# Chunk 0's experts by batch halves in fp32, and three wide operations moved from GpSimd to VectorE

**Profile.** How to read it: one execution, slowest core, us unless ns; L and a number is a source line. 1 busy time by engine, 2 the same in 40 slices (tenths; PEclk the granted TensorE clock), 3 DMA queues, 4 the chain that set the end, 5 groups by cost and what they waited for, 6 DMA issues and landing times.

```text
span 160.6 us, 4030 instructions
## 1 busy us (share of the span) xinstructions
PE 152.4 (95%) x1233; PEld 147.8 (92%) x1233; DVE 113.5 (71%) x486; ACT 98.5 (61%) x247; POOL 64.8 (40%) x163
## 2 busy tenths in 40 slices
PE   7988999999999999999999999999999999999970
PEld 7967678999999999999999999999999999999970
DVE  2589689789879848974799469845897486566451
ACT  3133875955883998558947793779365945842420
POOL 7307854406818781426060705451425407003002
PEclk9999999999999999999999999999999999999999
DMA  3439910000000000000010001010000010100101
GB/s 83 125 80 327 288 36 0 0 0 8 0 2 4 0 0 14 25 0 0 2 37 0 2 6 33 0 37 0 0 0 6 2 33 4 33 0 0 39 0 33
DMA packets 8453, 5.05 MB, mean 31 GB/s; under 512 B 1640, under 2 KB 7920, under 8 KB 8432
## 3 DMA queue, kind: packets, MB, share of 16 engines
q1 hardware_dynamic: 8224, 4.73, 10.5%
q10 hardware_dynamic: 144, 0.07, 0.1%
q0 software_dynamic: 64, 0.00, 0.0%
HBM read 3.74 MB, written 1.05 MB: 30 GB/s over the span
## 4 chain that ended last, share of the span: by engine, by line
PE 87%; DVE 5%; POOL 3%; issue 2%; POOLq 1%; DVEq 0%
PE D L762 35%; PE Z L748 8%; PE Z L750 8%; PE Z L749 8%; PE KR L593 7%; PE AT L593 5%; PE QK L593 3%; PE D L597 3%; PE TV L593 2%; PE Z L739 1%; PE Z L740 1%; PE Z L743 1%; PE AT L590 1%; POOL rstd L259 1%; DVE csum L914 1%
## 5 line engine op out<-in xcount | busy, mean ns | idle before, releaser
L762 PE MATMUL D<-w_sb,hid 128*128 128x128 f32 x504 | 66.1, 276 | 0.0
L762 PEld LDWEIGHTS D<-w_sb,hid 128*128 128x128 f32 x504 | 61.6, 191 | 0.3
L553 ACT ACTIVATE hid<-Z 128x512 f32<-128x512 f32 x64 | 37.9, 594 | 32.2 <-PE D L762 25.0
L1078 DVE SCALAR_TENSOR_TENSOR res<-D,gates,res 128x128 f32<-128x128 f32 x126 | 38.3, 345 | 20.7 <-PE D L762 19.3
L748 PE MATMUL Z<-x_hi,w_hi 128*128 128x256 f32 x112 | 36.7, 328 | 0.0
L750 PE MATMUL Z<-x_hi,w_lo 128*128 128x256 f32 x112 | 31.5, 281 | 0.0
L749 PE MATMUL Z<-x_lo,w_hi 128*128 128x256 f32 x112 | 31.5, 281 | 0.0
L259 POOL TENSOR_TENSOR rstd<-var_eps,neg_half 128x2 f32<-128x2 f32 (+1 forms) x32 | 25.0, 781 | 3.6 <-POOL var_eps L293 1.6
L293 POOL TENSOR_SCALAR var_eps<-moments 128x2 f32<-128x2 f32 x36 | 7.1, 198 | 37.5 <-DVE moments L816 26.6
L749 PEld LDWEIGHTS Z<-x_lo,w_hi 128*128 128x128 f32 x112 | 21.3, 190 | 0.2
L748 PEld LDWEIGHTS Z<-x_hi,w_hi 128*128 128x128 f32 x112 | 21.2, 189 | 0.3
(11 more groups left out here) (132 smaller groups left out, 260.5 us busy)
## 6 DMA issues: line engine op xcount, KB each, us to landing
x_rows<-in_L_attn_x SPq DMA_DIRECT2D x8, 128.0 KB, 3.0
w_sb<-in_L_ffn_w SPq DMA_DIRECT2D x1, 1024.0 KB, 6.4
out<-res SPq DMA_DIRECT2D x7, 128.0 KB, 1.8
att_w<-in_L_ffn_in_proj_w SPq DMA_DIRECT2D x1, 192.0 KB
mix_w<-in_L_attn_Wk SPq DMA_DIRECT2D x1, 64.0 KB, 2.2
mix_w<-in_L_attn_Wv SPq DMA_DIRECT2D x1, 64.0 KB, 2.3
mix_w<-in_L_attn_Wr SPq DMA_DIRECT2D x1, 64.0 KB, 2.2
mix_w<-in_L_attn_Wo SPq DMA_DIRECT2D x1, 64.0 KB, 2.2
```

What stands on the lines that cost most here:

```text
L553: nc.scalar.activation(hid[:, k % HG, :, :].rearrange("p t n -> p (t n)"), Z[k % 2][:, :], ACT.Gelu).then_inc(hid_set, 1)
L762: last = nc.tensor.matmul(D[k % 2][:, b * P:(b + 1) * P], hid[:, k % HG, t, b * P:(b + 1) * P], w2_sb[:, e, t, :], start=(t == 0), stop=(t ...
L1078: last = dve.scalar_tensor_tensor(out=res[:, c, b, :], in0=D[k % 2][:, b * P:(b + 1) * P], scalar=gates[:, c, b, e:e + 1], in1=res[:, c, b ...
```

**Starting point.**

| what | value |
|---|---|
| time, median of 3 runs | 162.32 us (162.09 to 162.35) |
| profiled execution | 162.35 us, span 160.6 us |
| TensorE busy | 152.4 us, 95% of the span; granted clock 1.00 |
| VectorE busy | 113.5 us, 71% |
| ScalarE busy | 98.5 us, 61% |
| GpSimd busy | 64.8 us, 40% |
| GpSimd, mean of one: wkv_in, res, xb (128x256) | 739, 726, 758 ns |
| filler products (D from ones) | 66 records, 11.1 us busy |

**Reference program.**

```python
# layer 1: RWKV-like mixing over T = 1024
xn = layernorm(x) * gamma + beta
k, v, r = xn @ Wk.T, xn @ Wv.T, xn @ Wr.T
kv = k * v
csum = cumsum(kv * sigmoid(time_decay) ** t, axis=1)          # along T
wkv = sigmoid(time_first) * kv + sigmoid(time_decay) * shifted(csum)
x = layernorm(x + (sigmoid(r) * wkv) @ Wo.T)
# layer 2: causal attention over the first axis (2 positions!), 16 heads of 8; then 8 experts, top 2
hn = layernorm(x) * ln1_w + ln1_b
x1 = x + attention(hn) @ out_proj_w.T + out_proj_b
hn2 = layernorm(x1) * ln2_w + ln2_b
gates = top2(softmax(hn2 @ router_w.T))                        # 8 experts, F = 256
y = sum over e of gates[e] * (gelu(hn2 @ w1[e]) @ w2[e])       # all 8 experts are computed
out = layernorm(x1 + y)
```

**Modification.** Chunk 0 is worked in two halves, batch 0 and then batch 1. Its normalisation, transposition, logits, routing and gates are done per half, its x1 is made from u directly (x1_terms, x1_first), and its 8 experts become 16 steps with the plain fp32 w1 on 128 columns; there is no x_hi or x_lo for it. Steps are numbered anew: 16 half steps, then up(16) to up(71) for chunks 1 to 7 as before. wkv_ins, xb_rows and res_rows run on VectorE in all chunks (xb_rows no longer in chunk 0). The order of the lists of all engines is changed with it, and the calls of keep_busy go from 33 to 24.

```diff
+            def x1_terms(b):
+                dve.wait_ge(shift_set[1], 1)
+                dve.wait_ge(att_b_set, 1)
+                dve.wait_ge(o_first_made, 1)
+                dve.scalar_tensor_tensor(out=x1_term[:, b, :], in0=Z[1][:, 0:P], scalar=shift[:, 1, 0, 1, b:b + 1],
+                                         in1=att_b_rows[:, :], op0=ALU.add, op1=ALU.add).then_inc(x1_term_set, 1)
...
+            def up_half(s):
+                e, b = s % E, s // E
+                if s == 0:
+                    pe.wait_ge(ld_w1, 16)
+                    pe.wait_ge(x1_begun, 1)
+                wait(pe, hid_set, s - 1)
+                pe.wait_ge(hn2T_half_set, b + 1)
+                for t in range(FT):
+                    last = project(Z[s % 2][:, t * P:(t + 1) * P], w1_sb[:, e, t * P:(t + 1) * P], hn2T[:, 0, b * P:(b + 1) * P])
+                last.then_inc(z_made, 1)
+
+            def down_half(s):
+                e = s % E
...
+                pe.wait_ge(hid_set, s + 1)
+                wait(pe, y_set, s - 1)
+                for t in range(FT):
+                    last = nc.tensor.matmul(D[s % 2][:, 0:P], hid[:, s % HG, t, 0:P], w2_sb[:, e, t, :], start=(t == 0),
+                                            stop=(t == FT - 1))
+                last.then_inc(down_done, 1)
...
+            def add_half(s):
+                e, b = s % E, s // E
+                dve.wait_ge(down_done, s + 1)
+                if e == 0:
+                    dve.wait_ge(res_set, 1)
+                    dve.wait_ge(gates_set, b + 1)
...
             begin_busy(10); turn_mix_weights(); turn_xn(0); keep_busy(2); make_k(0); make_v(0); turn_att_weights()
-            make_r(0); turn_rout_weights(); fold_value_out(); keep_busy(5); make_mix(0); fold_att_bias()
-            keep_busy(7); turn_xn(1); keep_busy(1); turn_hn(0); make_k(1); make_v(1); make_qo(0); make_kv(0)
-            keep_busy(1); make_score(0); make_r(1); turn_xn(2); make_att(0); keep_busy(5); make_v(2); keep_busy(2)
-            make_mix(1); turn_hn2(0); make_k(2); make_logits(0); make_r(2); up(0); up(1); turn_xn(3); up(2); up(3)
+            make_r(0); turn_rout_weights(); fold_value_out(); keep_busy(5); turn_xn(1); make_mix(0); fold_att_bias()
+            make_v(1); make_k(1); keep_busy(1); make_r(1); keep_busy(2); turn_hn_first(0); keep_busy(1)
+            make_o_first(); turn_hn_first(1); keep_busy(1); make_q_first(); make_kv(0); make_mix(1); make_score(0)
+            keep_busy(2); turn_hn2_half(0); make_att(0); make_logits(0); up_half(0); up_half(1); up_half(2)
+            down_half(0); up_half(3); up_half(4); turn_hn2_half(1); down_half(1); up_half(5); make_logits(1)
+            up_half(6); turn_hn(1); down_half(2); up_half(7); down_half(3); down_half(4); make_qo(1); make_kv(1)
...
-            wkv_ins(1); negate_mean0(3); shift0(3); res_rows(0); rstd2(0); variance1(1); rstd1(1); negate_mean1(1)
...
+            def wkv_ins(c):
...
+                dve.tensor_tensor(wkv_in[:, c % R], kv[:, c % R],
+                                   decay_tab[:, c * TB:(c + 1) * TB].rearrange("p (o t) -> p o t", o=1).to_broadcast([P, B, TB]),
+                                   ALU.mult).then_inc(wkv_in_set, 1)
...
+            att_bias_rows(); kv_product(1); wkv_ins(1); hn_first(0); scan(1); hn_first(1); wkv_sum(1); x1_terms(0)
+            x1_first(0); hd_cols(0); stats2_of(0, 0); mix_gated(1); moments2_of(0, 0); variance2_half(0)
+            qk_product(0); x1_terms(1); x1_first(1); u_sum(1); hn2_half(0); pv_product(0); stats1(1); hn2T_half(0)
+            x1_end(0); stats2_of(0, 1); moments2_of(0, 1); moments1(1); route_top(0); variance2_half(1); res_rows(0)
+            stats0(2); soft_rec(0); soft_exp(0); route_mark(0); soft_sum(0); hn2_half(1); soft_kept(0)
+            soft_inverse(0); gates_of(0); moments0(2); add_half(0); hn2T_half(1); add_half(1); low_w1(0); low_w1(1)
```

More of the change, by code:

```diff
@@ L29, in build @@
     HG = 4
+    STEPS = (NC + 1) * E
     R = 2
@@ L154, in build @@
         z_made, hid_set, down_done, y_set = sem("z_made"), sem("hid_set"), sem("down_done"), sem("y_set")
-        rstd1_both, hn_first_set, wkv_in0_set, xn_first_set, hn2_first_set = (
-            sem(n) for n in ("rstd1_both", "hn_first_set", "wkv_in0_set", "xn_first_set", "hn2_first_set"))
+        rstd1_both, hn_first_set, wkv_in0_set, xn_first_set = (
+            sem(n) for n in ("rstd1_both", "hn_first_set", "wkv_in0_set", "xn_first_set"))
         neg_mean_set = [sem(f"neg_mean_set{n}") for n in range(4)]
         shift_set = [sem(f"shift_set{n}") for n in range(4)]
-        var_first = [sem(f"var_first{n}") for n in range(3)]
+        var_first = [sem(f"var_first{n}") for n in range(2)]
+        hn_turned_first = [sem(f"hn_turned_first{b}") for b in range(B)]
+        hnT_first_set = [sem(f"hnT_first_set{b}") for b in range(B)]
+        o_first_made, x1_term_set, x1_first_set, hn2_half_set, hn2T_half_set = (
+            sem(n) for n in ("o_first_made", "x1_term_set", "x1_first_set", "hn2_half_set", "hn2T_half_set"))
+        var2_half = [sem(f"var2_half{b}") for b in range(B)]
+        rstd2_half_set = [sem(f"rstd2_half_set{b}") for b in range(B)]
+        hn2_turned_half = [sem(f"hn2_turned_half{b}") for b in range(B)]
         k_made, r_made, q_made, o_made, kdvd_made = (sem(n) for n in ("k_made", "r_made", "q_made", "o_made", "kdvd_made"))
@@ L162, in build @@
         ln2_moments = [sem(f"ln2_moments{b}") for b in range(B)]
-        xnT_first_set, hn2T_first_set, var1_second_set = (
-            sem(n) for n in ("xnT_first_set", "hn2T_first_set", "var1_second_set"))
-        hn2_turned_first = sem("hn2_turned_first")
+        xnT_first_set, var1_second_set = sem("xnT_first_set"), sem("var1_second_set")
         last_set = sem("last_set")
@@ L253, in to_rstd @@
             def to_rstd(c, n, kinds=1):
-                if c == 0 and n < 3:
+                if c == 0 and n < 2:
                     pool.wait_ge(consts_set, 2)
@@ L310, in variance2 @@
                 pool.wait_ge(ln2_moments[1], c + 1)
-                wait(pool, ln_rstd[2], c + 1 - R)
+                wait(pool, ln_rstd[2], c - R)
                 variance(c, 2, 1.0, EPS).then_inc(ln_var[2], 1)
@@ L363, in shift3 @@
                 shift_one(c, 3, c + 1)
[L365 to L386, removed]
@@ L490, in xp_rows, with hnT_first @@
                 last.then_inc(xp_set, 1)
+            def hnT_first(b):
+                act.wait_ge(ld_cols, 7 * 16)
+                act.wait_ge(hn_turned_first[b], 1)
+                affine(hnT[:, 0, 2 * b, :], (Z[0], QK)[b][:, 0:TB], LN1W, LN1B).then_inc(hnT_first_set[b], 1)
             def hnT_cols(c):
-                if c == 0:
-                    act.wait_ge(ld_cols, 7 * 16)
-                act.wait_ge(hn_turned, c + 1)
+                assert c > 0
+                act.wait_ge(hn_turned, c)
                 wait(act, o_made, c + 1 - R)
@@ L513, in hn2T_cols @@
                 assert c > 0
-                act.wait_ge(hn2_turned, c + 1)
-                wait(act, x_lo_set, c + 1 - R)
-                wait(act, logits_made, c + 1 - R)
+                act.wait_ge(hn2_turned, c)
+                wait(act, x_lo_set, c - R)
+                wait(act, logits_made, c + 2 - R)
+                if c == R:
+                    act.wait_ge(z_made, 2 * E)
                 affine(hn2T[:, c % R, :], AT[:, 0:N], LN2W, LN2B).then_inc(hn2T_set, 1)
-            def high_x_first():
-                act.wait_ge(hn2_turned_first, 1)
-                affine(x_hi[:, 0, :], D[0][:, 0:N], LN2W, LN2B).then_inc(x_hi_set, 1)
             def high_x(c):
@@ L526, in high_x, with logits_copy, route_tanh @@
                 nc.scalar.copy(x_hi[:, c, :], hn2T[:, c % R, :]).then_inc(x_hi_set, 1)
-            def logits_copy(c):
-                act.wait_ge(logits_made, c + 1)
-                nc.scalar.activation(lg[:, c].rearrange("p b e -> p (b e)"), AT[:, 0:B * E], ACT.Identity,
+            def logits_copy(r):
+                c, b0, b1 = routed(r)
+                act.wait_ge(logits_made, r + 1)
+                at = (D[0] if r == 0 else AT)[:, b0 * E:b1 * E]
+                nc.scalar.activation(lg[:, c, b0:b1].rearrange("p b e -> p (b e)"), at, ACT.Identity,
                                      scale=0.5).then_inc(logits_set, 1)
-            def route_tanh(c):
-                act.wait_ge(top_set, c + 1)
-                for b in range(B):
+            def route_tanh(r):
+                c, b0, b1 = routed(r)
+                act.wait_ge(top_set, r + 1)
+                for b in range(b0, b1):
                     last = nc.scalar.activation(l_tanh[:, c, b, :], lg[:, c, b, :], ACT.Tanh, bias=top[:, c, b, 0:1],
@@ L538, in route_tanh, with route_best, soft_den, gelu_half @@
                 last.then_inc(l_tanh_set, 1)
-            def route_best(c):
-                if c == 0:
+            def route_best(r):
+                c, b0, b1 = routed(r)
+                if r == 0:
                     act.wait_ge(best_cleared, 1)
```

(182 more changed lines are left out.)

299 lines of the change are left out of this document (150 added, 149 removed).

**Outcome.** Run time went up by 1.3%.

The changed kernel takes 164.06 us (median of 4 runs, 163.39 to 164.22) against 162.2 us before (median of 4 runs, 161.77 to 162.35). The ratio is 1.0128, with a 95% interval of 1.0107 to 1.0150: 1.9 us slower. Forecast were 161.4 us and a range of 159.4 to 163.4 us.

A forecast was written before the change was run, and what follows sets the result against it. TensorE was taken to bound the kernel, never without work from 26.05 to about 155 us. Terms -2.0 - 0.2 + 1.4 = -0.8 us, with waits about unchanged, gave 161.4 us, range 159.4 to 163.4.

The forecast's parts named there:

- Early start: Chunk 0's batch 0 skips attention: first half product at about 22 us, some 4 us earlier, most of it not gain.
- The filler: Filler on TensorE: 33 calls become 24, so 18 of 66 records go, 2.0 us saved.
- The fp32 halves: Chunk 0's expert products on TensorE: two fp32 halves replace each split product, 8 x 0.18 = 1.4 us more.
- a transposition that is no longer doubled: On TensorE: one doubled transposition goes, 0.2 us saved.
- The waits: TensorE waiting on VectorE: nearly full in chunk 0, later 1.2 us per 17 us chunk fits; about as much waiting as today.
- The way to the other side: Chunk 0: VectorE's order fills, third half product's gates late, TensorE stands 2 us more, 163.7 us; chance of slower 0.27.

**Why the prediction was wrong.**

**Early start: right.** The first expert product was forecast at about 22 us and came at 21.58 us. That most of this is not gain was right too: of 3.6 us won, 1.9 us of products only moved behind the start.

**The filler: right in size by luck, wrong in reason.** 2.0 us were booked for 18 records of filler (products of ones that nobody reads) that go away. With nine filler calls taken out of the kernel before, and nothing else, the ratio was 1.0011 (0.9989 to 1.0033), and with nine put back into the changed kernel 1.0110 against 1.0128: filler stands in waiting time, and its going saves nothing that these runs can show. What saves about as much (3.6 - 1.9 = 1.7 us) is the shorter chain to the first expert.

**The fp32 halves: right.** Forecast as 1.4 us more, less 0.2 us for a transposition that is no longer doubled; the products of the whole kernel without the filler rose from 137.1 to 138.3 us, by 1.2 us.

**The waits: wrong, and this is the step that failed.** "About as much waiting of TensorE as today", and that 1.2 us more per chunk "fits" into VectorE, was argued from VectorE's busy share. Measured, TensorE's waits behind the first expert product rose from 1.4 to 3.8 us. These 2.4 us turn a gain of 0.5 us into a loss of 1.9 us, and they are the main cause. Two things make such waits, as runs show: the wide operations on VectorE (decays, bias rows and result sums, 128x256 each) and the new order of the lists. With the three operations moved to VectorE in the kernel before, and no halves, TensorE's waits rose from 1.4 to 3.4 us and the time by 1.24%, as much as the whole change (1.28%), though mostly at other products than in the changed kernel. With one place of VectorE's, ScalarE's and TensorE's list each changed in the changed kernel, and all work kept, 0.9 us of the waits went (162.78 us, ratio 1.0051).

**Why idle time on VectorE did not help.** In each chunk (128 of the 1024 positions) VectorE's list carries two chains in one order: the mixing (kv, decays, scan, wkv, mixed) and the attention (qk, x1, pv, end of x1, statistics). On GpSimd the decays and bias rows ran beside them; on VectorE they stand ahead of one of the two. In the changed kernel chunk 4's decays and scan (0.46 and 0.78 us) hold the end of chunk 3's x1 from about 64.1 to 65.02 us, and TensorE stands for 0.7 us around 69 us; in the kernel before, that scan stood behind the end of x1. One of the three changes of place put it back there. But with the wide operations alone moved, putting the decays behind pv and the bias rows forward only moved the waits to the mixing product (164.42 us, ratio 1.0155). Busy time is not the measure: with the wide operations of chunks 2 to 7 back on GpSimd VectorE fell from 120.4 to 115.3 us, TensorE's waits rose to 5.8 us, and the time to 165.77 us; among other things VectorE's scans now waited 3.8 us for decays from GpSimd, in an order made for VectorE.

**The way to the other side.** The prediction named it: VectorE's fixed order fills up, TensorE stands 2 us more, 163.7 us. The size was nearly right (2.4 us measured), though 2 us on the forecast 161.4 us make 163.4 us, and the other 0.3 us have no term. The place was not right, so the near hit is luck: up to 45 us, with chunk 0's gates, the waits grew by only 0.5 us; 1.6 us came at 60 to 72 and 107 to 124 us, where VectorE was 79 and 74% busy.

The Trainium skill, page "GPSIMD Engine Reference", section "4.1 Engine selection", says to put elementwise work on VectorE, since GpSimd takes about twice as long for two inputs. The trace agrees for one operation, with a factor of 1.7 (739 against 425 ns); the time of the kernel went the other way, by 1.24% with these operations alone moved.

Open: how the 1.5 us of new waits that the three changes of place leave divide between the wide operations and the regenerated lists, and what the halves would bring with lists of their own and the wide operations on GpSimd.

**What to carry to other kernels.**

Before moving work to a faster engine, look at which steps behind it in that engine's list feed the bottleneck, and add the operation's time to their chain; a free share of 29% said nothing about that here. When the bottleneck never stops, an earlier start is worth only the waiting that it removes, and taking filler out of that waiting brought nothing. An assignment of work to engines and the order of the lists belong together: moving the wide operations in lists made for the other assignment cost about 1% in either direction (1.0124 towards VectorE; 1.0241 against 1.0128 back to GpSimd).

**What the runs showed of the hardware.**

TensorE's full clock came at different times in different executions, and that moved all that follows by up to some 0.8 us. Up to some 13 us the kernel before and the one with nine filler calls less have the same list for TensorE. In the profiled execution of the first the four transpositions at 5.47 us take 1.06 us; in that of the second they come at 5.19 us and take 0.60 us:

```profile
5.47 1.06 PE L590 MATMUL Z<-ident,mix_w 128*128 128x128 f32 x4
```

```profile
5.19 0.60 PE L590 MATMUL Z<-ident,mix_w 128*128 128x128 f32 x4
```

The first entry of the granted clock in the two traces, at the higher level (2.4 GHz), is at 7.22 and at 4.86 us, and the first expert product comes at 26.05 and at 25.23 us. Ahead of that entry the windows view prints 1.00 as well, for want of one. The spread does not need the filler: 16 executions of the kernel before alone have spans of 159.8 to 160.6 us. The changed kernel's profiled execution started like the second one:

```profile
5.15 0.63 PE L596 MATMUL Z<-ident,mix_w 128*128 128x128 f32 x4
```

So the profiled spans of the kernel before and the changed one differ by 1.1 us where the medians differ by 1.9 us. The Trainium skill, page "TensorE: Matmul & The Clock Gate", section "What's actually happening", says that the point of transition varies between runs; these rows agree.

The mean clock of a whole run can mislead: the kernel before took 161.5 us at a mean of 0.994 and 162.36 us at 1.000. In the profiled execution of the changed kernel with three places of its lists swapped, the granted clock did fall to its lower level (1.2 GHz) around 19 to 21 us, after a stretch in which TensorE was busy 2.68 of 4 us (windows: PE, PEld, DVE, ACT, POOL, clock):

```profile
14.00:18.00 4.00, 2.68 (x17) 2.03 (x17) 3.52 (x12) 1.96 (x5) 1.75 (x3) 1.00 1.03 318
...
19.00:20.00 1.00, 1.00 (x7) 1.00 (x6) 0.96 (x4) 0.39 (x1) 0.19 (x1) 0.50 1.16 288
```

Its first expert product came at 22.12 us in place of 21.58. The changed kernel, equally busy in that stretch (2.69 us), kept 1.00 in its own.
